# A two-layer decoder on one core: per-token extremes for the text scale, and one four-step pipeline in place of three passes

### What does this kernel compute?

```python
def bitnet_linear(x, W, b):
    w_scale = jnp.maximum(jnp.mean(jnp.abs(W)), 1e-05)
    qW = jnp.sign(W) * (jnp.abs(W) > 0.5 * w_scale).astype(W.dtype)
    i_scale = jnp.maximum(jnp.max(jnp.abs(x)), 1e-08) / 127.0
    qx = jnp.clip(jnp.round(x / i_scale), -128.0, 127.0)
    out = jnp.einsum('...i,oi->...o', qx, qW) * (w_scale * i_scale)
    return out + b
...
x = x + _L1_attn_ref(_layernorm(x, axis=-1), ...)      # causal attention
x = x + _L1_xattn_ref(_layernorm(x, axis=-1), ...)     # its text_embeddings are the normalised x
...
fused = bitnet_linear(text_embeddings, W_txt, b_txt)
```

### Which lines change?

In the causal attention VectorE takes, for each group of four tiles, the maximum and the minimum of each token of the finished `x`, one in each of two steps; the loop runs six steps longer. The scale of the text part is worked out from them: the larger distance of a token's extremes from its mean, times its reciprocal deviation, gives the token's largest normalised magnitude. The pass that turned and copied all groups, the rounding pass and the product pass are replaced by one block in which normalising, turning, rounding out of PSUM, clipping, product and scaling of successive groups overlap. The maxima of the product are no longer taken, and the clearing of `stat` ahead of the part is left out.

```diff
-    FIRST, LAST, CHAIN = -6, 17 if plain else 6, NG + 7
+    FIRST, LAST, CHAIN = -6, 17 if plain else 12 if causal else 6, NG + 7
...
+            def extremes(g, kind):
+                v, at = x[:, 4 * g:4 * g + 4, :], slice(4 * g, 4 * g + 4)
+                dve.wait_ge(s_x, 4 * g + 4)
+                dve.tensor_reduce(out=sb["x_max" if kind == ALU.max else "x_min"][:, at], in_=v, axis=AX.X, op=kind)
+
...
                     t = tile(s, 5)
                     if t is not None:
                         stats(t)
+                    for lag, kind in ((9, ALU.max), (11, ALU.min)):
+                        g = quad(s, -lag)
+                        if causal and g is not None:
+                            extremes(g, kind)
                 t = tile(s, 0)
                 if t is not None:
...
+    s_dist, s_far, s_norm = (sem(n + tag) for n in ("distances_", "farthest_", "normed_"))
...
-            dve.tensor_reduce(out=sb["amax"][:], in_=sb["stat"][:], axis=AX.X, op=ALU.max).then_inc(s_max, 1)
+            values = sb["stat"][:]
+            if tag == "text":
+                above, below = sb["dif"][:], sb["var"][:]
+                dve.tensor_tensor(above, sb["x_max"][:], sb["mean"][:], ALU.subtract)
+                dve.tensor_tensor(below, sb["mean"][:], sb["x_min"][:], ALU.subtract).then_inc(s_dist, 1)
+                dve.wait_ge(s_dist, 1)
+                dve.tensor_tensor(above, above, below, ALU.max).then_inc(s_far, 1)
+                dve.wait_ge(s_far, 1)
+                dve.tensor_tensor(above, above, sb["rstd"][:], ALU.mult).then_inc(s_norm, 1)
+                dve.wait_ge(s_norm, 1)
+                values = above
+            dve.tensor_reduce(out=sb["amax"][:], in_=values, axis=AX.X, op=ALU.max).then_inc(s_max, 1)
             dve.wait_ge(s_row, 1)
...
-def quantise(nc, sb, sem, tag, src, dst, parts=P):
...
-def bit_linear(nc, sb, ps, sem, tag, weight, bias, src, dst, parts=P):
...
+def text_product(nc, sb, ps, sem):
+
+    s_norm, s_turn, s_round, s_quant, s_prod, s_out = (sem("t_" + n) for n in (
+        "normed", "turned", "rounded", "quantised", "product", "ready"))
+    x, xn, rnd = sb["x"], sb["xn4"], sb["hT4"]
+    qt = sb["sT"].bitcast(BF16)[:, :, 0:512]
+    TB, PB = ps[0:2], ps[2:4]
+    w = slice(WS["txt"], WS["txt"] + 1)
+
+    def at(s, lag):
+        return s - lag if 0 <= s - lag < NG else None
+
     with nc.Block() as block:
+        @block.vector
+        def _(dve):
+            def normalise(g):
+                after(dve, s_turn, g - 1)
+                for j in range(4):
+                    t = 4 * g + j
+                    ins = dve.tensor_scalar(xn[:, g % 2, j, :], x[:, t, :], sb["mean"][:, t:t + 1], sb["rstd"][:, t:t + 1],
+                                            ALU.subtract, ALU.mult)
+                ins.then_inc(s_norm, 1)
+
+            def clip(g):
+                dve.wait_ge(s_round, g + 1)
+                after(dve, s_prod, g - 1)
+                dve.tensor_scalar(qt[:, g % 2, :], rnd[:, g % 2, :], ROUND, 127.0, ALU.subtract, ALU.min).then_inc(s_quant, 1)
+
+            for s in range(NG + 3):
+                g = at(s, 0)
+                if g is not None:
+                    normalise(g)
+                g = at(s, 3)
+                if g is not None:
+                    clip(g)
+
+        @block.tensor
+        def _(pe):
+            def turn(g):
+                pe.wait_ge(s_norm, g + 1)
+                after(pe, s_round, g - 1)
+                for j in range(4):
+                    mm = pe.transpose(TB[g % 2][:, P * j:P * j + P], xn[:, g % 2, j, :], sb["ident"][:])
+                mm.then_inc(s_turn, 1)
+
+            def product(g):
+                pe.wait_ge(s_quant, g + 1)
+                after(pe, s_out, g - 1)
+                pe.matmul(PB[g % 2][:, :], lhsT=sb["t_txt"][:], rhs=qt[:, g % 2, :], start=True, stop=True).then_inc(s_prod, 1)
+
+            for s in range(NG + 4):
+                g = at(s, 1)
+                if g is not None:
+                    turn(g)
+                g = at(s, 4)
+                if g is not None:
+                    product(g)
+
         @block.scalar
         def _(act):
+            def round_x(g):
+                act.wait_ge(s_turn, g + 1)
+                after(act, s_quant, g - 1)
+                act.activation(rnd[:, g % 2, :], TB[g % 2][:, :], ACT.Identity, bias=sb["roundc"][:, 0:1],
+                               scale=sb["inv"][:, 0:1]).then_inc(s_round, 1)
+
+            def scale_out(g):
+                act.wait_ge(s_prod, g + 1)
+                act.activation(sb["G3"][:, 512 * g:512 * g + 512], PB[g % 2][:, :], ACT.Identity, bias=sb["bb_txt"][:, 0:1],
+                               scale=sb["osc"][:, w]).then_inc(s_out, 1)
+
+            for s in range(NG + 5):
+                g = at(s, 2)
+                if g is not None:
+                    round_x(g)
+                g = at(s, 5)
+                if g is not None:
+                    scale_out(g)
 
...
-    qa, qb = half[:, 0:TOK], half[:, TOK:2 * TOK]
-
-    with nc.Block() as block:
-        @block.vector
-        def _(dve):
-            dve.memset(sb["stat"][:], 0.0)
-    turn_x(nc, sb, ps, sem, "text")
+    qa = half[:, 0:TOK]
+
     input_scale(nc, sb, ps, sem, "text")
-    quantise(nc, sb, sem, "text", sb["G3"], qb)
-    bit_linear(nc, sb, ps, sem, "txt", "txt", "bb_txt", qb, sb["G3"])
+    text_product(nc, sb, ps, sem)
...
-def turn_x(nc, sb, ps, sem, tag):
...
```

More of the change, by code:

```diff
@@ L700, in _ @@
                 sp.wait_ge(s_ctx, 64)
[L703 to L727, removed]
 WS = {n: i for i, n in enumerate(("d2v", "img", "txt", "att0", "att1", "f1", "f2"))}
@@ L996, in _ @@
             dve.memset(sb["stat"][:], 0.0)
-def quantise(nc, sb, sem, tag, src, dst, parts=P):
-    s_r, s_q = sem("rounded_" + tag), sem("quantised_" + tag)
-    W, N = 1024, TOK // 1024
-    with nc.Block() as block:
+def text_product(nc, sb, ps, sem):
[7 more added lines that the diff above has]
+        return s - lag if 0 <= s - lag < NG else None
+    with nc.Block() as block:
+        @block.vector
[37 more added lines that the diff above has]
+                    product(g)
@@ L1004, in _ @@
         @block.scalar
         def _(act):
[L1006 to L1015, removed]
@@ L1017, in _ @@
-        @block.vector
-        def _(dve):
[L1019 to L1024, removed]
-def bit_linear(nc, sb, ps, sem, tag, weight, bias, src, dst, parts=P):
-    s_m, s_d = sem("mm_" + tag), sem("dst_" + tag)
-    w = slice(WS[weight], WS[weight] + 1)
-    with nc.Block() as block:
[L1032 to L1057, removed]
@@ L1857, in decoder_kernel @@
         for name, width in (("wsum", 7), ("wall", 7), ("wscale", 7), ("wthr", 7), ("wnthr", 7), ("osc", 7),
-                            ("osc_img", 7), ("roundc", 1), ("stat", 17), ("amax", 1), ("amaxall", 1), ("isc", 1), ("b_ks", 2), ("b_kb", 2), ("amax_row", P),
+                            ("osc_img", 7), ("roundc", 1), ("stat", 17), ("amax", 1), ("amaxall", 1), ("isc", 1), ("x_max", NT), ("x_min", NT), ("b_ks", 2), ("b_kb", 2), ("amax_row", P),
                             ("inv", 1), ("avg", BATCH), ("hmax", 4)):
```

### What does the profiler show before the change?

One profiled execution on the slowest core, in us unless ns is written; L12 is line 12 of the kernel. 1 busy time (PEld: TensorE's weight loads), 2 busy tenths in 40 slices (PEclk: granted clock), 3 DMA queues, 4 the chain that ended last, 5 costly groups with the idle time before them and its releaser, 6 DMA issues. The chain is left out here.

```text
span 1630.1 us, 45466 instructions
## 1 busy us (share of the span) xinstructions
PE 1391.4 (85%) x18495; PEld 921.1 (57%) x18550; DVE 1188.8 (73%) x2492; ACT 841.0 (52%) x1460; POOL 534.2 (33%) x570
## 2 busy tenths in 40 slices
PE   3999999599999959997899999964665576899998
PEld 1677777357777743333667667741454144466665
DVE  5788888468888858983778778986356977456654
ACT  1467666345555527771665765535675275333331
POOL 2254653532322129604553545400232001322100
PEclk9999999699999979997999999965898698999999
DMA  5002210001010100000000000000000000242433
GB/s 238 18 19 60 58 20 16 1 15 21 18 21 17 20 1 1 1 1 4 14 16 18 16 15 15 15 1 1 2 3 3 0 1 1 61 113 67 106 94 92
DMA packets 25275, 49.01 MB, mean 30 GB/s; under 512 B 7280, under 2 KB 8304, under 8 KB 24432
## 3 DMA queue, kind: packets, MB, share of 16 engines
q1 hardware_dynamic: 25072, 46.14, 11.6%
HBM read 29.59 MB, written 4.72 MB: 21 GB/s over the span
## 5 line engine op out<-in xcount | busy, mean ns | idle before, releaser
L451 DVE TENSOR_REDUCE sb_ring<-banks 128x16 f32<-128x1024 f32 x192 | 234.4, 1221 | 87.0 <-PE banks L204 55.2
L361 ACT ACTIVATE sb_ring<-banks 128x1024 f32<-128x1024 f32 x192 | 196.7, 1025 | 153.5 <-PE banks L230 150.6
L454 DVE TENSOR_TENSOR sb_ring<-banks,sb_ring 128x1024 f32<-128x1024 f32 x192 | 235.1, 1225 | 6.6
L246 PE MATMUL banks<-sb_ring 128*64 128x18 f32 x6144 | 216.2, 213 | 3.3 <-DVE sb_ring L465 3.3
L246 PEld LDWEIGHTS banks<-sb_ring 128*64 128x64 f32 x6144 | 197.9, 139 | 33.4 <-issue 33.4
L230 PE MATMUL banks<-sb_pack_first,sb_ring 128*128 128x128 f32 x1536 | 209.0, 280 | 8.1 <-POOL sb_G L667 4.3
L230 PEld LDWEIGHTS banks<-sb_pack_first,sb_ring 128*128 128x128 f32 x1536 | 170.3, 142 | 52.7 <-issue 49.5
L597 POOL TENSOR_SCALAR sb_ring<-sb_x,sb_mean,sb_rstd 128x128 f32<-128x128 f32 x120 | 94.1, 796 | 213.7 <-PE banks L168 213.7
L204 PE MATMUL banks<-sb_G,sb_ring 32*64 32x256 f32 x3072 | 132.8, 401 | 12.8 <-DVE sb_ring L454 12.4
L1689 POOL TENSOR_SCALAR sb_ring<-sb_x,sb_mean,sb_rstd 128x128 f32<-128x128 f32 x56 | 44.6, 810 | 240.8 <-PE banks L1516 240.8
L667 POOL TENSOR_SCALAR sb_G<-sb_G 128x512 bf16<-128x512 f32 (+1 forms) x48 | 92.2, 1921 | 68.3 <-ACT sb_G L426 66.4
(11 more groups left out here) (254 smaller groups left out, 2724.7 us busy)
## 6 DMA issues: line engine op xcount, KB each, us to landing
sb_G<-scratch_comb SPq DMA_DIRECT2D x64, 256.0 KB, 6.8
sb_G<-sb_ring SPq DMA_DIRECT2D x720, 16.0 KB
sb_x<-in_x SPq DMA_DIRECT2D x8, 512.0 KB, 8.2
out_x<-sb_x SPq DMA_DIRECT2D x8, 512.0 KB, 8.1
sb_G<-in_ctxT SPq DMA_DIRECT2D x4, 768.0 KB, 5.3
sb_G<-in_pack_early SPq DMA_DIRECT2D x1, 2688.0 KB, 15.4
sb_pack_rest<-in_pack_rest SPq DMA_DIRECT2D x1, 2399.5 KB, 20.6
scratch_comb<-sb_ring SPq DMA_DIRECT2D x8, 64.0 KB
```

Source lines behind the costliest of these rows:

```text
L246: mm = pe.matmul(OB[h, 2 * VW * c:2 * VW * c + 2 * VW], lhsT=pt[:, t % 2, P * c + 64 * b:P * c + 64 * b + 64], rhs=vb[:, g % 2, j, b, c, : ...
L361: act.activation(pt[:, t % 2, :].rearrange("p (g n) -> p g n", g=2), sb["banks"][:, 4:6, :], ACT.Exp).then_inc(s_exp, 1)
L451: dve.tensor_reduce(out=nmx[:, t % 2, :].rearrange("p (g h) -> p g h", g=4), in_=scores, axis=AX.X, op=ALU.max).then_inc(s_max, 1)
L454: dve.tensor_tensor(heads(sx[:, t % 2, :]), scores, nmx[:, t % 2, :].rearrange("p (g h) -> p g h", g=4) .unsqueeze(3).to_broadcast([P, 4, ...
```

### What were the times without the change?

| | |
|---|---|
| median of three runs | 1629.8 us |
| the profiled execution, its time | 1631.93 us |
| its span | 1630.1 us |
| mean granted TensorE clock | 0.931 |
| PE busy | 1391.4 us (85%) |
| DVE busy | 1188.8 us (73%) |
| ACT busy | 841.0 us (52%) |
| POOL busy | 534.2 us (33%) |

### Faster or slower?

The kernel now needs 1.1% less time.

The changed kernel took 1614.6 us, the median of four runs (1613.26 to 1615.77), against 1631.1 us (1628.01 to 1633.69, four runs). The ratio is 0.9894 with a 95% interval of 0.987 to 0.9917: 16.5 us, 1.1%, faster. The profiled execution took 1613.26 us with a span of 1611.4 us, 18.7 us less than the span before. Its granted clock was 0.941 on average.

The account below looks back on a forecast made before the run. The prediction took the text part to be bound by passes that each wait for the last, and TensorE to pace the causal attention. 1629.8 - 20.3 + 3.8 gave 1613.3 us, predicted as 1613, from 1607 to 1620.

Parts of the forecast that it names:

- a saving of 20.3 us in the text part: Text part: scale first and one pass of the rest take 32 instead of 52.3 us.
- a cost of 3.8 us in the causal attention: Causal attention: 32 added reductions cost about 2.5 us over the stage plus 1.3 us for the last group's two.
- The scale's time: Start of the text part: about 2 us as before, about 3.1 us with four more operations on 64 columns.
- The step that put the period of the pipeline at 1.6 us a group: Text part: VectorE 1.42 us, ScalarE 1.35 us, TensorE close; three evenly loaded engines counted as 1.6 us a group.
- TensorE close to the same period: Text part's pipeline: TensorE turns and multiplies at about half clock, close to ScalarE's 1.35 us a group.
- The pipeline with its drain: Text part after the scale: 16 groups at 1.6 us and 3.5 us to drain, 29 us.
- The 2.5 us for the steps of the attention: Causal attention: one of a group's two reductions falls into VectorE's idle time, the other overruns its slack by about 0.2 us.
- the step from VectorE's lateness to time: Causal attention: reductions overrunning the 0.44 us free before the scores, and the last two, cost 3.8 us together.
- the last group's two reductions: End of the causal attention: these two stand behind everything and cost 1.3 us.
- The way to the other side: Causal attention: each added reduction delays the scores fully, 21.4 us, giving 1630.9 us; chance of slower overall 0.02.

### Why was the prediction right in its total, and where its terms missed?

The forecast was 1613 us, between 1607 and 1620; the measured time is 1614.6 us, 16.5 us below the kernel before. It was the sum of a saving of 20.3 us in the text part and a cost of 3.8 us in the causal attention. In the traces the saving is 23.1 us and the cost 9.1 us; both terms were too small, by 2.8 and by 5.3 us, and that they nearly cancel is luck. The two changed stages together gave 14.0 us in the traces, not 16.5; the rest of the 18.7 us between the two traced spans lies in stages that were not changed and that differ by several us from run to run.

**The main cause of the gain is the one pipeline in place of three passes.** The text part took 33.3 us instead of 56.4. With the scale taken early and the maxima gone, but the three passes kept, it took 51.1 us and the kernel 1631.0 us, no faster than before: the early scale and the missing maxima are worth 5.2 us, the pipeline that the early scale allows 17.8 us. The 17.8 us hold the overlap of the steps and the 16 copies that ScalarE no longer makes, by estimate at most 16 x 0.60 = 9.6 us of them; the two were not measured apart.

**The scale's time, 3.1 us before the first normalisation, was right.** It took 3.3 us, from the first subtraction of the extremes at 1087.65 to the first normalisation at 1090.94.

**The step that put the period of the pipeline at 1.6 us a group was too high.** The rows gave 1.42 us for VectorE and 1.35 us for ScalarE, and the forecast took 1.6 us because three engines were so evenly loaded. VectorE and ScalarE do not wait: from one clip to the next it is 1.36 us, with both free of idle time. Each engine works one step behind the one before it, and two buffers between them cover the latency. The forecast had TensorE close to the same period, at about half clock; it was not. Its granted clock read 0.50 up to about 1096 us and 1.00 from 1097 us to the drain, so four turns took 0.66 us instead of 1.11 and the product 0.38 us instead of about 0.61. At half clock the two would add up to 1.72 us by these durations, more than the 1.36 us (an estimate), so the period rests on a rise of the clock that the forecast did not have. The pipeline with its drain took 26.0 us, not 29. In the passes of the kernel before the clock never left 0.50; in the kernel with the early scale and three passes the clock rose twice, for about 3 us each, and fell back.

**The 2.5 us for the steps of the attention came out by luck.** The attention is a loop of one step for each of 64 tiles, numbered from 0. The prediction held that in every group of four one of the two reductions falls into idle time and the other overruns its slack by 0.2 us, 2.5 us in all. The changed kernel had indeed lost 1.9 us by step 60 and 2.5 by step 61, but not in that way. With the 20 reductions before step 49 kept and the last 12 left out, the attention took 335.7 us, 0.2 more than with none in the kernel before. In the changed kernel 0.3 us were lost by step 48, and the seven reductions of steps 49 to 61 cost the other 2.2 us, 0.3 us each. VectorE has its least room from step 49 on, where it also sums the image context: in the kernel before it was busy for 14.42 of 18 us just ahead of these steps and for 15.40 of 17 us in them.

**What failed is the step from VectorE's lateness to time: 3.8 us by durations, 9.1 us measured.** TensorE waited 1.29 us for one subtraction and, two steps later, 1.20 us for another, and behind the second wait the granted clock fell from 1.00 to 0.50 for the next 12 us. In those the next two steps lost 3.1 us more, and the end of the stage took 3.9 us more than before, of which the last group's two reductions, 1.3 us in the forecast, account for 1.2: from the last tile's statistics to the next stage it took 2.55 us instead of 1.37. The kernel before with the reductions alone showed a fall right behind the first of these waits (341.4 us for the stage), the kernel with three passes one behind the second (344.4 us). Without any of the reductions, and with only the 20 early ones, TensorE had no wait above 0.7 us for such a subtraction, and the clock stayed at 1.00 until the last tiles. With products that nobody reads laid over the waits, the clock stayed at 1.00 to the end of the stage, and the stage took 340.8 us with all reductions in it, although those products themselves cost 2.4 us at one step. They add work in steps without a wait too, so it is not shown that the waits alone bring the fall. The Trainium skill, on the page "TensorE: Matmul & The Clock Gate", section "A second HAM failure mode: psum-queue depth-cycling", tells of a kernel in which TensorE idles briefly between groups of products often enough for its clock to swing between the two rates. The traces agree in direction: the three with these waits have the fall, and the one in which they were filled does not. They also show that not each such wait brings it: in the changed kernel the clock read 1.00 through the first, and in the one with the added products it read 1.00 through a wait of 1.38 us ahead of step 58. What decides it stays open.

**The way to the other side did not come about.** It had each of the 32 reductions delay the scores by its full 0.67 us, 21.4 us. The attention lost 9.1 us.

How much the reductions cost in the whole kernel is less sure than in the stage. By the ratios of the medians to those of the kernel before, the kernel without them is 0.28% (4.6 us) faster than the changed one, and the kernel before is 0.95% slower with them; the traced runs give 9.1 and 5.9 us for the stage. When and for how long the clock falls differs from run to run, in the stages that are the same in all kernels as well: the first attention took between 286.3 and 289.2 us. Between 285 and 290 us, near its end, the granted clock read 0.50 in the three traces in which it took 288.7 us or more, and 0.99 or 1.00 in the two in which it took 286.3 and 286.5 us.

### What carries over to other kernels?

When a value over all tokens (a scale) separates passes, look for a form of it that can be had while an earlier stage still runs: the early scale and the maxima that it saves gave 5.2 of the 23.1 us here, the one pipeline that it allows, with its overlap and without the copies between passes, 17.8. Before putting reductions on an engine "with idle time", look for the idle time in the very steps where they will run; 20 of them cost 0.2 us here and the other 12, which ran in the last steps, cost 8.9. And where TensorE sets the pace, waits of about a microsecond can cost several through its clock, so late work belongs behind the loop or into steps in which TensorE does not wait for the engine.

### What did the runs show of the hardware?

- The granted clock of TensorE fell from 1.00 to 0.50 behind a wait of 1.20 us, in a stretch in which it was busy for 3.80 of 5 us, and it stayed at 0.50 for 12 us in which it was busy all the time. In the kernel before with the reductions alone the fall came behind a wait of 1.29 us and was over about 7 us later. A wait of 1.38 us, in the kernel with added products, and the changed kernel's first, of 1.29 us, brought no fall.
- A chain of turns, roundings, clips and products with two buffers between each pair of engines ran at 1.36 us a group, the sum of what the busiest engine needs from the start of each of its operations to the start of the next, with VectorE and ScalarE both free of idle time.
- A clip of 512 columns from fp32 to bf16 took 0.42 us and a reduction of 512 fp32 columns 0.67 us on VectorE. The Trainium skill, "VectorE: DVE Perf Modes", section "The perf-mode tier table (the rule you actually need)", has `tensor_scalar` on fp32 data in SBUF run in a doubled mode and `tensor_reduce` in the single one only. The trace agrees in direction, with 0.42 against 0.67 us.
